# Remaining rows of probabilities and of x turned by 68-row transposes; x turned once for four images

**Profiler page.** One profiled execution on the slowest core, in us unless ns is written; L12 is line 12 of the kernel. 1 busy time (PEld: TensorE's weight loads), 2 busy tenths in 40 slices (PEclk: granted clock), 3 DMA queues, 4 the chain that ended last, 5 costly groups with the idle time before them and its releaser, 6 DMA issues.

```text
span 1694.7 us, 41102 instructions
## 1 busy us (share of the span) xinstructions
PE 1596.8 (94%) x12400; PEld 1557.6 (92%) x12400; DVE 1162.8 (69%) x3014; ACT 950.9 (56%) x2685; POOL 799.8 (47%) x1541
## 2 busy tenths in 40 slices
PE   5589999999999999999999999999999999999986
PEld 4589999999999999999999999999999999999986
DVE  3457677766767776676776667777676777667664
ACT  3346565655556665555665555566555656555542
POOL 1135446445445544445554544554454464454453
PEclk9789999999999999999999999999999999999998
DMA  5101211101121110212110121211012111011000
GB/s 161 39 15 40 59 47 47 49 25 48 38 57 46 46 46 15 55 45 55 48 44 28 32 57 46 54 43 43 28 38 57 46 47 49 25 47 40 28 18 15
DMA packets 44158, 74.77 MB, mean 44 GB/s; under 512 B 7060, under 2 KB 41176, under 8 KB 41432
## 3 DMA queue, kind: packets, MB, share of 16 engines
q1 hardware_dynamic: 44120, 74.28, 16.9%
HBM read 47.85 MB, written 17.89 MB: 39 GB/s over the span
## 4 chain that ended last, share of the span: by engine, by line
PE 74%; issue 9%; DVE 7%; POOL 7%; ACT 2%; DMA 1%; POOLq 0%; DVEq 0%; SPq 0%; ACTq 0%
PE attention L609 12%; PE attention L610 11%; PE attention L611 11%; PE feed_forward L748 10%; PE feed_forward L749 9%; PE transposing L614 7%; PE feed_forward L780 5%; PE feed_forward L783 5%; PE transposing L637 3%; PE transposing L617 2%; POOL rstd L471 2%; DVE bn L1284 1%; POOL hid_T_lo L525 1%; POOL one_over_norm L521 1%; DVE feed_forward_parts L1334 1%
## 5 line engine op out<-in xcount | busy, mean ns | idle before, releaser
L525 POOL TENSOR_TENSOR hid_T_lo<-feed_forward_parts,hid_T_hi 128x256 fp32r<-128x256 f32 (+1 forms) x384 | 304.8, 802 | 117.6 <-ACT hid_T_hi L982 116.6
L1326 DVE SCALAR_TENSOR_TENSOR feed_forward_parts<-feed_forward_parts,feed_forward 128x256 f32<-128x256 f32 (+1 forms) x384 | 167.8, 437 | 99.8 <-ACT feed_forward_parts L1052 94.7
L1334 DVE TENSOR_TENSOR feed_forward_parts<-feed_forward_parts,feed_forward 128x256 f32<-128x256 f32 (+1 forms) x384 | 165.2, 430 | 102.4 <-PE feed_forward L749 90.7
L748 PE MATMUL feed_forward<-z_T_hi,w_up_T_hi 128*128 128x256 f32 (+1 forms) x768 | 226.4, 313 | 1.3 <-DVE feed_forward_parts L1326 1.3
L780 PE MATMUL feed_forward<-w_down_T_hi,hid_T_hi 128*128 128x256 f32 (+1 forms) x864 | 215.1, 288 | 12.7 <-POOL hid_T_lo L525 12.7
L748 PE MATMUL feed_forward<-z_T_hi,w_gate_T_hi 128*128 128x256 f32 (+1 forms) x768 | 219.5, 304 | 1.2 <-DVE z_T_lo L1218 1.2
L466 POOL TENSOR_TENSOR minus_mean<-mean_var,minus_one 128x2 f32<-128x2 f32 (+1 forms) x128 | 24.9, 195 | 400.4 <-DVE mean_var L1294 269.0
L982 ACT ACTIVATE hid_T_hi<-feed_forward_parts 128x256 fp32r<-128x256 f32 (+1 forms) x384 | 164.3, 428 | 85.9 <-DVE feed_forward_parts L1334 85.9
L783 PE MATMUL feed_forward<-w_down_T_hi,hid_T_lo 128*128 128x256 f32 (+1 forms) x864 | 210.2, 283 | 0.0
L749 PE MATMUL feed_forward<-z_T_lo,w_gate_T_hi 128*128 128x256 f32 (+1 forms) x768 | 208.5, 290 | 0.0
L749 PE MATMUL feed_forward<-z_T_lo,w_up_T_hi 128*128 128x256 f32 (+1 forms) x768 | 208.2, 289 | 0.0
(11 more groups left out here) (151 smaller groups left out, 4969.0 us busy)
## 6 DMA issues: line engine op xcount, KB each, us to landing
raw_pixels<-in_x SPq DMA_DIRECT2D x32, 1176.0 KB
out_h<-result SPq DMA_DIRECT2D x64, 256.0 KB, 2.2
x_rem_stacked<-x_split_rem_hi SPq DMA_DIRECT2D x128, 32.0 KB, 2.0
h<-in_txt SPq DMA_DIRECT2D x64, 60.0 KB, 1.8
x_rem_stacked<-x_split_rem_lo SPq DMA_DIRECT2D x64, 32.0 KB, 2.4
h_rem_next<-in_txt SPq DMA_DIRECT2D x64, 17.0 KB
result<-x_norm_rem_next SPq DMA_DIRECT2D x16, 68.0 KB
h_rem<-h_rem_next SPq DMA_DIRECT2D x16, 68.0 KB
```

The lines of the kernel that those rows point to most:

```text
L525: nc.gpsimd.tensor_tensor(hidT[1][:, c, 0:ff_cols], hid[HID(m_par, c)][:, 0:ff_cols], hidT[0][:, c, 0:ff_cols].bitcast(F32), ALU.subtract) ...
L748: nc.tensor.matmul(dst, weights[0], right[0], start=start, stop=False)
L1326: nc.vector.scalar_tensor_tensor(ga[c % 2][:, 0:ff_cols], th[c % 2][:, 0:ff_cols], 1.0, fb[(2 * c) % 3][:, 0:ff_cols], ALU.add, ALU.mult). ...
L1334: nc.vector.tensor_tensor(hid[HID(m_par, c)][:, 0:ff_cols], ga[c % 2][:, 0:ff_cols], fb[(2 * c + 1) % 3][:, 0:ff_cols], ALU.mult).then_inc ...
```

**Timings so far.**

- median of 3 runs: 1692.32 us (1691.85 to 1694.55)
- profiled execution: 1696.94 us, span 1694.7 us
- mean granted TensorE clock: 0.983
- TensorE busy: 1596.8 us (94%), 12400 matmul records
- TensorE weight loads: 1557.6 us (92%)
- VectorE busy: 1162.8 us (69%)
- ScalarE busy: 950.9 us (56%)
- GpSimd busy: 799.8 us (47%)
- chain that ended last: TensorE 74%, issue 9%, VectorE 7%, GpSimd 7%, ScalarE 2%, DMA 1%

**Task.**

```python
patches = patches.transpose(0, 2, 4, 1, 3, 5).reshape(B, NUM_PATCHES, PATCH_DIM)
h = einsum('bnd,de->bne', patches, W_embed) + b_embed + pos_embed
h = concatenate([h, txt], axis=1)                       # 64 x 273 x 256
# attention on x = layernorm(h)
q, k, v = x @ Wq.T, x @ Wk.T, x @ Wv.T
attended = softmax(q @ k.T) @ v
y = attended + x
h = h + y / norm(y)
# feed forward on z = layernorm(h), hidden size 768, integer weights / 127
h = h + (silu(z @ wg.T) * (z @ wu.T)) @ wd.T
```

**Patch.** The 17 remaining columns of a transposed block used to be made by `pick`: an ordinary float32 product with 17 or 18 columns of the identity. For the probabilities it becomes a transpose of the 68 rows from the top of the third tile, which fills 68 columns of PSUM, of which those up to `wide` are read as before. For x, the 68 rows of the quad are transposed once, when j is 0, and split into a new tile `x_T_rem` by one more copy on ScalarE and one more subtraction on VectorE per half; for every image GpSimd copies that image's 17 columns of both parts and both halves from there to `x_T`. The two parts of `x_T` become one tile, `x_both`. The copies of ScalarE and VectorE for x shrink from 273 to 256 columns.

```diff
         h_rem = sb("h_rem", [RROWS, dim])
-        xT = split("x_T", [P, DC, wide])
+        x_both = sb("x_T", [P, 2, DC, wide], F32R)
+        xT = [x_both[:, i] for i in range(2)]
+        x_rem_T = sb("x_T_rem", [P, 2, DC, RROWS], F32R)
         tT = split("xw_T", [P, DC, T_WIDE])
...
         proj_split = sem("proj_split")
+        x_rem_T_set = sem("x_T_rem_set")
+        x_rem_T_lo = sem("x_T_rem_lo")
         x_hi = sem("x_hi")
...
 
+            def gather_x_rem(n, j, quad):
+                if j == 0:
+                    pool.wait_ge(x_rem_T_lo, DC * quad + DC)
+                    pool.sem_inc(pool_passed, 1)
+                nc.gpsimd.tensor_copy(x_both[:, :, :, MAIN:tokens],
+                                      x_rem_T[:, :, :, REM * j:REM * (j + 1)].bitcast(F32)).then_inc(x_rem_T_set, 1)
+
             def gather_u_rem(n, j):
...
             normalise_x_rem(None)
+            gather_x_rem(0, 0, 0)
             for t in range(T):
...
                 copy_rem_probs(n)
+                if s.ahead and not s.last_j:
+                    gather_x_rem(n + 1, s.next_j, s.next_quad)
                 low(0)
...
                 low(3)
+                if s.ahead and s.last_j:
+                    gather_x_rem(n + 1, s.next_j, s.next_quad)
                 low(4)
...
                 if s.ahead:
+                    gather_x_rem(n + 1, s.next_j, s.next_quad)
                     inverse_std_and_shift(0, n + 1, False, 0)
...
                 return nc.tensor.transpose(dst, src, ident[0:rows, 0:rows])
-
-            def pick(dst, src, rows, first, count):
-                return nc.tensor.matmul(dst, src, ident[0:rows, first:first + count],
-                                        start=True, stop=True)
 
...
                 for t in range(T):
-                    turn(tp[bank][:, t * P:(t + 1) * P], xn[par][:, t, f * P:(f + 1) * P], P)
-                pick(tp[bank][:, MAIN:tokens], xn_next[:, f * P:(f + 1) * P], RROWS, REM * j, REM
-                     ).then_inc(transposed, 1)
+                    done = turn(tp[bank][:, t * P:(t + 1) * P], xn[par][:, t, f * P:(f + 1) * P], P)
+                if j == 0:
+                    done = turn(tp[bank][:, MAIN:FF_WIDE], xn_next[:, f * P:(f + 1) * P], RROWS)
+                done.then_inc(transposed, 1)
 
...
                 pe.wait_ge(tp_split, x_ready)
+                if f == 0:
+                    pe.wait_ge(x_rem_T_set, n + 1)
                 if bank_free is not None:
...
                     pe.wait_ge(exped, (T + 1) * n + T + 1)
-                pick(tp[bank][0:rows, MAIN:wide], probs[:, T, at:at + rows], P, 0, wide - MAIN
+                turn(tp[bank][0:rows, MAIN:FF_WIDE], probs[0:RROWS, T, at:at + rows], RROWS
                      ).then_inc(transposed, 1)
...
 
+            def x_tokens_hi(f, j, use, bank):
+                act.wait_ge(transposed, use + 1)
+                if j == 0:
+                    nc.scalar.activation(x_rem_T[:, 0, f, :], tp[bank][:, MAIN:FF_WIDE], ACT.Copy)
+                nc.scalar.activation(xT[0][:, f, 0:MAIN], tp[bank][:, 0:MAIN], ACT.Copy).then_inc(tp_hi, 1)
+
             def move_pixels(pair, step):
...
             for f in range(DC):
-                tokens_hi(xT[0], f, tokens, USE_X + f, (USE_X + f) % 2)
+                x_tokens_hi(f, 0, USE_X + f, (USE_X + f) % 2)
             for f in range(DC):
...
                     for f in range(DC):
-                        tokens_hi(xT[0], f, tokens, s.use(f"x{f}"), s.bank(f"x{f}"))
+                        x_tokens_hi(f, s.next_j, s.use(f"x{f}"), s.bank(f"x{f}"))
                 if s.last_j:
...
                 if s.ahead:
-                    tokens_hi(xT[0], 0, tokens, s.use("x0"), s.bank("x0"))
+                    x_tokens_hi(0, s.next_j, s.use("x0"), s.bank("x0"))
                     x_part(n + 1, s.m_par, 1)
-                    tokens_hi(xT[0], 1, tokens, s.use("x1"), s.bank("x1"))
+                    x_tokens_hi(1, s.next_j, s.use("x1"), s.bank("x1"))
                 high(4)
...
                 lo_part(dst[1][:, f, 0:width], tp[bank][:, 0:width], dst[0][:, f, 0:width], tp_hi, his, tp_split)
+
+            def x_tokens_lo(f, j, quad, his, bank):
+                if j == 0:
+                    lo_part(x_rem_T[:, 1, f, :], tp[bank][:, MAIN:FF_WIDE], x_rem_T[:, 0, f, :], tp_hi, his, x_rem_T_lo)
+                lo_part(xT[1][:, f, 0:MAIN], tp[bank][:, 0:MAIN], xT[0][:, f, 0:MAIN], tp_hi, his, tp_split)
 
...
             for f in range(DC):
-                tokens_lo(xT, f, tokens, USE_X + f, (USE_X + f) % 2)
+                x_tokens_lo(f, 0, 0, USE_X + f, (USE_X + f) % 2)
             for f in range(DC):
...
                 if s.ahead:
-                    tokens_lo(xT, 0, tokens, s.his("x0"), s.bank("x0"))
+                    x_tokens_lo(0, s.next_j, s.next_quad, s.his("x0"), s.bank("x0"))
                 ups(4)
                 if s.ahead:
-                    tokens_lo(xT, 1, tokens, s.his("x1"), s.bank("x1"))
+                    x_tokens_lo(1, s.next_j, s.next_quad, s.his("x1"), s.bank("x1"))
                 if s.last_j:
...
                 if s.ahead:
-                    tokens_lo(xT, 0, tokens, s.his("x0"), s.bank("x0"))
+                    x_tokens_lo(0, s.next_j, s.next_quad, s.his("x0"), s.bank("x0"))
                 add_normed(n, s.par, 0)
...
                 if s.ahead:
-                    tokens_lo(xT, 1, tokens, s.his("x1"), s.bank("x1"))
+                    x_tokens_lo(1, s.next_j, s.next_quad, s.his("x1"), s.bank("x1"))
                 h2_statistics(n, s.par, False, 0)
```

**After the run.** Change in run time: +2.2%.

The changed kernel took 1730.67 us (median of 4 runs, 1723.53 to 1733.61) beside 1692.51 us of the kernel before (4 runs): a ratio of 1.0217, with a 95% interval from 1.0185 to 1.025. It is slower by 38 us where 14 us less were forecast.

A forecast was written before the change was run, and what follows sets the result against it. TensorE was taken to bound the kernel, busy for 1596.8 of 1694.7 us. A gross gain of 30 us less 4.5, 8 and 3 gave 14 us net: 1678 us expected, between 1667 and 1686.

The forecast's parts named there:

- the copy of the remaining columns: GpSimd's added copies: nearest takes 239 ns, one goes ahead of the z chain; the remaining 0.24 us copies, 15 us, mostly hide.
- the chain to normalised z: End of each fourth image: it already holds TensorE 10.5 us; added evictions and a copy cost 0.5 us x 16, 8 us.
- The price of the stream: TensorE's transposes: a pick holds 0.14 us, one more transpose 0.07 us; probabilities save 13.4 us, x 16.4 us, gross about 30.
- What was to take it back: Three losses against the gross 30 us: 4.5 us patch fill wait, 8 us z chain, 3 us hidden low parts.
- The wait of the second transposing of x for the patch fill: In half of the images, 8.9 us over 32 waits already; an earlier first transposing lengthens it by 32 x 0.14 = 4.5 us.
- the small evictions: Two on ScalarE and two on VectorE ahead of the z chain each fourth image; within that chain's 8 us.
- The waits for the hidden low part: TensorE's waits on the low parts of the hidden tile: 3 us allowed for their growing longer.
- The way to the other side: Added copies and evictions in series with the chain releasing z and hidden parts: about 1700 us; slower had chance 0.03.

**Why the prediction was wrong.**

**The main cause: VectorE's loop no longer stays loaded.** The change adds two instructions ahead of VectorE's loop and two inside it. With it VectorE stands still for 3.1 us at each of the 13 jumps back of the loop, its code is fetched anew each time (83 packets of the instruction queue for 17, and from 300 to 1500 us 59 for none), z's low part is late, and TensorE waits 35.8 us for it in place of 1.2. Behind 7 of the 13 gaps the clock is then granted at the lower level of 1.2 GHz for a few microseconds. Four no-ops added to VectorE's program in the kernel before, and nothing else, gave the same gaps and 1742.7 us for 1692.5. The changed kernel with GpSimd's copy moved earlier takes 1715.8 us with the reload, and 1655.1 us when besides four setup instructions are moved off VectorE so that the loop ends where it used to, at its 573rd instruction: the reload costs 60.7 us, more than the whole measured loss of 38 us. The prediction counted the instructions added to VectorE only by the time they run; the place of its loop was a term put at nothing, and this is the step that failed. It couldn't be read in the rows of the kernel before, since a loop that stays loaded leaves no trace; its only sign was the 17 packets of the instruction queue on the page, for a loop of 14 passes.

**Second cause, also missed: the order of GpSimd.** The prediction put the copy of the remaining columns that GpSimd makes for each image at its own length, 0.24 us, in the chain to normalised z. Its length is right (median 241 ns). But in each fourth image it stood behind the norm of the remaining rows, for which GpSimd sits idle 2.5 us, and the projection of x, which before needed no result of GpSimd at that point, waits for it: 15 gaps of about 2.06 us. With the copy ahead of the norm they vanish and the kernel takes 1715.8 us and not 1730.7: 15 us net. The other 16 of 31 us were no loss, since the gap covered 20 us of two waits (for the hidden low part and for normalised z) that come back once it is gone; by the waits alone 11 us would be left, and what makes up the 4 us between isn't shown. Gaps in series hide one another; only the run with the gap removed gives its worth.

**The price of the stream was right in kind and too small.** The prediction took 0.14 us for a pick (the float32 product that made the remaining columns) and 0.07 us for a transpose, a gross gain of 30 us. With both causes removed (the copy moved earlier, four setup instructions off VectorE) the timelines show the prices. First a block of x and the next product in the kernel before, then one with neither pick nor third transpose in the mended kernel, then three transposes of the probabilities there:

```profile
834.52 0.38 PE L614 MATMUL transposing<-identity,x_norm 128*128 128x128 f32 x2
834.74 0.29 PE L617 MATMUL transposing<-identity,x_norm_rem_next 68*128 68x17 f32 x2
834.88 0.37 PE L748 MATMUL feed_forward<-z_T_hi,w_gate_T_hi 128*128 128x256 f32 x1
...
815.13 0.38 PE L639 MATMUL transposing<-identity,x_norm 128*128 128x128 f32 x2
815.26 0.36 PE L772 MATMUL feed_forward<-z_T_hi,w_gate_T_hi 128*128 128x256 f32 x1
...
806.00 0.44 PE L639 MATMUL transposing<-identity,probs 128*128 128x128 f32 x3
806.24 0.36 PE L772 MATMUL feed_forward<-z_T_hi,w_gate_T_hi 128*128 128x256 f32 x1
```

Two transposes hold 0.13 us and three hold 0.24; four held 0.36 in the kernel before, and so did two and a pick, which makes two records. Over the groups of both traces from 300 to 1500 us the medians are 0.36 us for two and a pick, 0.25 for three transposes and 0.14 for two. So a record that is added to a group costs 0.11 us, and a pick 0.22. The mistake was to split a group by the starts inside it: the 0.22 us between the first transpose and the pick held part of the pick's cost. Worked out again: 96 blocks of x at 0.22 (21 us), 32 at 0.11 (4 us), 128 of the probabilities at 0.11 (14 us) and 64 narrower ones at 0.08 (0.33 before, 0.25 after; 5 us) make 44 us. With neither cause the kernel took 1655.1 us, 38.3 us under the kernel before.

**What was to take it back did so only in part.** The wait of the second transposing of x for the patch fill (transposed patches, split on VectorE) grew from 8.9 to 12.2 us in that run. Counted by starts it takes back a little more: the second block of such a pair starts 0.76 us behind the first in the kernel before and 0.77 us there, so all that the first block saves is lost, 16 x 0.22 + 16 x 0.11 = 5 us where 4.5 were forecast: right. The chain to normalised z was to grow by 8 us; its wait went from 10.5 to 10.9 us, so the small evictions (the copies out of PSUM) cost it nothing: wrong. The waits for the hidden low part grew from 12.7 to 14.9 us, 2.2 where 3 were forecast. 44 less these 8 us is 36 us, 2 us from the measured 38.3. That it comes so near is in part luck: the waits are not all counted by starts.

**The way to the other side** was named as the added copies and evictions in series with the chain that releases z. A copy did come in series, but ahead of the projection and by its place in a queue and not its length, and that is 15 us of the loss. The larger part came from no added work, but from where VectorE's loop lies.

Taken one after the other, -38 us for the shorter stream, +61 us for the reload and +15 us for the order of GpSimd make the measured +38 us (1730.67 - 1692.51 = 38.2 us). They must, since each is the difference of neighbouring runs on the way from the kernel before to the changed one; in another order the shares would differ, as the reload put into the kernel before alone costs 49 to 51 us.

**What to carry to other kernels.**

Read the packets of the instruction queue on the page before and after a change: here they rose by five per pass when VectorE's loop no longer stayed loaded, and the first instruction of a pass showed a gap, booked as "issue" in five of the seven kernels that reloaded. A few no-ops in the old kernel tell whether it is that; four instructions taken out of VectorE's setup were worth 61 us here, more than the change. An operation given to an idle engine costs what stands ahead of it in that engine's order, not its own length, and a stream's price is read from whole groups against whole groups.

**What the runs showed of the hardware.**

- VectorE's loop of 370 to 372 instructions runs without a reload when it begins behind 201 or 203 instructions and ends at the 573rd of the built program. It stalls about 3.1 us per pass when it ends at the 577th (behind 205 or 207) and about 3.6 us when it ends at the 575th (behind 204). Whether the start or the end decides is open. The page "Runtime: NRT & Kernel Launch" of the Trainium skill, section "Instruction fetch mechanics", describes a small instruction memory that is filled in blocks and a taken branch whose target is no longer held as a fetch that stalls; the gap at the jump back, with the instruction queue at work in it, agrees. It gives 512 instructions held in two blocks of 256. By these figures, as an estimate, a limit of the end between 573 and 575 would be the border of a block; the next border would then lie near 830, and the loop moved on by 190 places (396 to 767) would lie in two blocks and stay held. It was still loaded anew (86 packets), so the measurement decides: where a loop stays loaded has to be measured.
- What is fetched in a pass, (0.68 - 0.14) MB over 13 passes or about 42 KB, comes as some five packets. In the pass shown of the changed kernel three of them fall between 860.0 and 864.5 us, around the stall.
- In the changed kernel with 190 no-ops at the start of VectorE's program the stall was shorter: TensorE's longest wait for z's low part was 1.9 us for 2.8. Why this place is milder is open.
- A gap of 2 to 3 us on TensorE was followed by a stretch at half clock in some passes and not in others. Between 1 and 7 us behind the end of VectorE's gap the granted clock fell in 7 of 13 passes of the changed kernel, in 12 with GpSimd's copy moved ahead of the norm, in 13 with this and x's remaining rows split once for both halves, in 7 of the kernel before with two no-ops ahead of the loop and two in it, and in 5 with all four ahead. Two passes of the kernel before with two and two (length, busy time and instructions of TensorE, its weight loads, VectorE, ScalarE and GpSimd, granted clock, DMA share, GB/s):

```profile
768.00:770.00 2.00, 0.00 (x0) 0.00 (x0) 0.49 (x2) 0.02 (x1) 0.00 (x0) 1.00 0.16 50
772.00:774.00 2.00, 2.00 (x17) 2.00 (x17) 1.35 (x4) 1.55 (x6) 0.28 (x1) 1.00 0.00 0
...
875.00:877.00 2.00, 2.00 (x14) 2.00 (x14) 0.90 (x3) 1.03 (x4) 0.28 (x1) 0.61 0.00 0
877.00:879.00 2.00, 2.00 (x8) 2.00 (x8) 1.24 (x4) 0.98 (x3) 0.69 (x1) 0.54 0.00 0
```

The first of them, 768 to 774 us, keeps the full clock, the second falls to the lower level. The mean granted clock was 0.977 there and 0.970 in the changed kernel with the copy moved, both with the reload. An estimate from these figures: what the clock takes is (1 - granted clock) x span. Against the kernel without the reload that is 11 us more in the first (0.977 of 1743.1 us, 0.983 of 1694.7) and 27 us more in the second (0.970 of 1714.3 us, 0.985 of 1654.0). With the 35 us by which TensorE's wait for z_T_lo grew in both, it makes 46 and 62 us, where the spans grew by 48 and 60. So the clock accounts for the reload costing 50 us in the one and 61 us in the other; why it falls at more of the gaps in the second isn't shown.
